# Attention-only steps: ScalarE copies the turned probabilities, VectorE masks their lower half, GpSimd their upper half

## The chip, the cores and the metric

The kernel runs on one core of a Trainium2 chip. A core has TensorE (matmuls, PE in the profile, its weight loads PEld), VectorE (DVE), ScalarE (ACT), GpSimd (POOL), SyncE (SP, which here issues the transfers) and 16 DMA engines. Each engine works through its own queue in order, and queues wait for one another through semaphores. The metric is the time of one execution on the device in microseconds. Three runs of the kernel before took 1298.02, 1302.00 and 1301.99 us, with a median of 1301.99.

## The reference

One layer over 8 blocks of 512 tokens with 256 features, in float32: attention with 16 heads of 16 features, rotary positions and a window of 128 keys, a layer norm, a feed-forward part with a gate, and a second layer norm.

```python
q, k, v = split(x @ Wqkv);  q, k = rope(q), rope(k)
allowed = (dist <= 0) & (dist >= -(128 - 1))
weights = softmax(where(allowed, q @ k.T / sqrt(16), -inf))
x = layernorm(x + (weights @ v) @ Wout)
h = silu(x @ w1.T * s1) * (x @ w2.T * s2)
h = gelu(h @ h1.T * sh1);  h = gelu(h @ h2.T * sh2)
out = layernorm(x + h @ w3.T * s3)
```

## The kernel before

All matrix work is done in three passes of high and low halves of the numbers. Every block of 512 tokens is cut into 16 steps: 4 groups of 4 heads, and in a group 4 tiles of 128 queries. Step T computes the scores of tile T (`scores`, L775), for which a query tile meets its own 128 keys and the 128 before them.

A tile then travels through the engines over several steps. ScalarE copies the half of the scores that belongs to the tile's own keys (`copy_scores`, L1042), VectorE puts the other half over it where the window asks for it and takes the minimum (`merge`, L1303, L1307). One step later ScalarE takes the exponentials with their sums (`exponentials`, L1052), two steps later VectorE inverts the sums (L1327) and GpSimd, named POOL, multiplies (`normalise`, L1671). Three steps later TensorE turns the tile with four transposes into the bank `ps_probT` (`prob_transpose`, L787), and VectorE copies it under two masks into `probT` (`masks`): the lower part goes to the tile's own keys (L1317), the upper one to those before (L1319). Four steps later TensorE weighs V with `probT` (`weigh`, L800), for all four tiles of a group at once, in the group's last step.

```python
op = dve.copy_predicated(probT[i][:, :, 0:P], lower_s[:].unsqueeze(1).broadcast_to([P, GH, P]), turned)
if i > 0:
    op = dve.copy_predicated(probT[i - 1][:, :, P:2 * P],
```

The bank `ps_probT` is single: the transposes of a tile wait until both masks of the tile before are done.

Between these stand the projections of the next block, which share one bank, `ps_misc`, in a fixed order: Q and K halves A and B (L692), V in two halves (L701, copied out by ScalarE's `stage_v`, L1028), the output projection P (L712) and N, the turning of the normalised rows (L755). The tables at the head of the file set their steps (`QK_A`, `V_STEP`, ...). Each waits until the one before has been read.

Steps 0 to 23 hold attention alone, since the feed-forward part of block 0 starts at step `FFN_AT` = 24; in them TensorE gets three matmuls without use (`warm`, L869) in a step that has no projection. At step 21 comes the output projection of block 0, at 21 and 22 its residual and statistics on VectorE (`residual`, L1342 to L1354) and the inverse deviation on POOL (L1654 to L1665), at 22 the scaling (L1361), at 23 N and its copies on ScalarE (L1068) and VectorE (L1368); then the first feed-forward matmul (L862) may start. From step 24 to 151 every step has three pieces of feed-forward matmuls beside attention. The last part, some 440 us, has none of the changed code.

The order on each engine is written out: one loop over the steps T for each engine, whose calls stand in the order in which they are to be issued. In the attention-only steps TensorE's order is scores, transposes, weighing, projections or warming matmuls. ScalarE's is copies of scores, exponentials, V copy, and then the rest.

Of the kernel before, what the change touches and what calls it, by code (L numbers as in the profile page):

```python
# [7 lines left out]
ALU = mybir.AluOpType  # L8
# [31 lines left out]
QK_A = (6 - 16, 13 - 16)  # L40
# [13 lines left out]
WARM_FIRST, WARM_STEP = 14, 3  # L54
# [9 lines left out]
FFN_AT = 24  # L64
STEP_PIECES = 3
# [136 lines left out]
def build(nc, x, xT, wqkv, wout, wffn, wh2, w3, s1, s2, sh1, sh2, s3, cos, sin, lower, upper, bias, ident, out):  # L202
    x_v = x.rearrange("(b t p) d -> b p t d", b=NB, t=NT)
    out_v = out.rearrange("(b t p) d -> b p t d", b=NB, t=NT)
    with ExitStack() as ctx:
# [89 lines left out]
        half0 = sb("half0", [P, 2, TB])  # L295
        assert cursor[0] <= zone_h0_end
# [59 lines left out]
        exp_done, probT_done, mask_done = sem("exp_done"), sem("probT_done"), sem("mask_done")  # L356
        head_done, head_read = sem("head_done"), sem("head_read")
# [35 lines left out]
        def qk_count(g):  # L393

            return 64 * (g // NQK + 1) + (16 * MOVES - 64 if g % NQK < WHOLE else 0)

# [285 lines left out]
        def _(pe):  # L682
# [96 lines left out]
            def prob_transpose(T):  # L779

                pe.wait_ge(prob_ready, T + 1)
                if T == 0:
                    pe.wait_ge(v_ready, 2)
                else:
                    pe.wait_ge(mask_done, T)
                for c in range(GH):
                    mm = pe.transpose(ps_probT[:, c * P:(c + 1) * P], prob[T % NPROB][:, c, :], ident_s[:, :])  # L787
                mm.then_inc(probT_done, 1)
# [17 lines left out]
            def weigh_behind(T):  # L806

                b, s = divmod(T, STEPS)
                i = s % NT
                if i < NT - 1:  # L810
                    return
                pe.wait_ge(mask_done, T + 1)
                for j in range(NT):
                    weigh(b, s // NT, j)
# [81 lines left out]
            for T in range(STEP_END):  # L896
# [3 lines left out]
                if LAG_WEIGH <= T < STEPS * NB + LAG_WEIGH and b >= 0:  # L900
                    weigh_behind(T - LAG_WEIGH)
                if LAG_TURN <= T < STEPS * NB + LAG_TURN:
                    prob_transpose(T - LAG_TURN)
                if LAG_WEIGH <= T and b < 0:
                    weigh_behind(T - LAG_WEIGH)
# [3 lines left out]
                if T < FFN_AT and not late and not misc_uses(T, True):  # L909
                    warm(ps_ffn[2], wq_hi[:, 0, 0:P], wq_hi[:, 1, 0:TB], WARM_STEP)  # L910
                for i in range(STEP_PIECES):
                    if i == STEP_PIECES - 1 and 0 <= b < NB:
# [3 lines left out]
                    if 0 <= b < NB:  # L916
                        piece(b, STEP_PIECES * f + i)
                for use in late:
                    if not (0 <= b < NB and use[0] in MIDDLE):
# [102 lines left out]
        def _(act):  # L1022
# [22 lines left out]

            def exponentials(T):
# [30 lines left out]
            def h0_top(b, m):  # L1077

                act.wait_ge(gate_ready, KH * b + m + 1)
                if b == 0:  # L1080
                    act.wait_ge(qk_out, QK_STORES)
                    for g in range(WHOLE):
                        act.wait_ge(qk_in[g], qk_count(g))
                wait_count(act, ffn_done, UNITS * b)
# [110 lines left out]
            for T in range(STEP_END):  # L1195
# [69 lines left out]
        def _(dve):  # L1265
# [190 lines left out]
            for T in range(STEP_END):  # L1456
# [50 lines left out]
                for j in range(NRING, SLOTS):  # L1507
# [105 lines left out]
        def _(pool):  # L1613
# [27 lines left out]
            def weight_bottom(j):  # L1641

                pool.wait_ge(w_hi_ready, j + 1)
                pool.tensor_tensor(ring_lo[j % NRING][:], ring_raw[j % NRING][:], ring_hi[j % NRING][:].bitcast(F32),
                                   ALU.subtract).then_inc(w_split, 1)
# [77 lines left out]
            qk_bottom(0, 1)  # L1723
            for T in range(STEP_END):
# [21 lines left out]
                for j in range(NRING):  # L1746
                    if T == RAW_STEP[j] + 1:
                        weight_bottom(j)
# [88 lines left out]
```

## Time and profile before

| | |
|---|---|
| profiled execution | 1299.93 us |
| its span | 1298.1 us |
| busy in the span: PE / DVE / ACT / POOL | 1252.5 / 813.5 / 646.5 / 514.8 us |
| attention-only steps, 19.58 to 118.70 us: PE busy | 80.20 of 99.12 us, mean granted clock 0.85 |
| there: DVE / ACT / POOL busy | 74.84 / 59.35 / 49.48 us |

The span runs from the first to the last instruction; the execution is 1.8 us longer. "Busy" counts the time in which an engine has an instruction in work. The granted clock is the share of 2.4 GHz that TensorE got; it has two levels, 1.00 and 0.50 (2.4 and 1.2 GHz), and a mean between them says how long each held.

### The profile page before, as it was taken

What the parts mean: (1) busy time and instruction counts of PE and PEld (TensorE: products, weight loads), DVE (VectorE), ACT (ScalarE), POOL (GpSimd) and SP (SyncE); (2) the same over time, 40 slices, a digit from 0 to 9 for tenths busy, and PEclk for the clock granted to TensorE, in tenths of its full rate; (3) what the DMA queues carried; (4) which work ended last, traced back from release to release, by engine and by line L of the source; (5) the groups of instructions that cost most, each with busy time, mean ns of one, the idle gap of its engine ahead of it and who ended that gap; (6) DMA issues with size and microseconds to landing.
All of it is one profiled execution on the core that took longest, in us unless ns stands there. A gap on an engine that the chain in (4) does not pass through costs nothing.

```text
span 1298.1 us, 21683 instructions
## 1 busy us (share of the span) xinstructions
PE 1252.5 (96%) x7219; PEld 1004.3 (77%) x7219; DVE 813.5 (63%) x1508; ACT 646.5 (50%) x1858; POOL 514.8 (40%) x540
## 2 busy tenths in 40 slices
PE   9878999999999999999999999999999999999997
PEld 6546777777777777777777777788888888888886
DVE  5778866854864864674685672418766557557554
ACT  4565654653644654464465461347484373374332
POOL 3464532642542452363264580329735104204201
PEclk8889999999999999999999999999999999999998
DMA  6674898786687688589588967888894674674521
GB/s 166 172 208 110 224 319 281 222 264 205 193 258 240 186 243 269 182 217 303 175 222 284 326 264 252 296 301 301 285 403 171 203 267 163 206 272 155 178 98 49
DMA packets 110382, 296.49 MB, mean 228 GB/s; under 512 B 13376, under 2 KB 22208, under 8 KB 110144
## 3 DMA queue, kind: packets, MB, share of 16 engines
q1 hardware_dynamic: 110176, 294.98, 70.6%
q8 instruction: 58, 0.95, 0.3%
q14 instruction: 52, 0.43, 0.1%
q10 hardware_dynamic: 96, 0.13, 0.1%
HBM read 205.93 MB, written 80.22 MB: 220 GB/s over the span
## 4 chain that ended last, share of the span: by engine, by line
PE 88%; DVE 3%; DMA 3%; SPq 2%; ACT 2%; issue 1%; POOL 1%; ACTq 0%; DVEq 0%; POOLq 0%
PE bank L862 37%; PE bank L1001 23%; PE bank L935 7%; PE bank L787 5%; PE bank L775 4%; PE bank L800 4%; PE bank L692 3%; PE bank L712 2%; PE bank L701 2%; DMA ring_raw<-in_wffn 1%; DMA ring_lo<-w_lo_d 1%; ACT prob L1052 1%; PE bank L869 1%; PE bank L755 0%; PE bank L976 0%
## 5 line engine op out<-in xcount | busy, mean ns | idle before, releaser
L1001 PE MATMUL bank<-op_hi,wc 128*128 128x512 f32 x880 | 281.4, 390 | 0.0
L1671 POOL TENSOR_TENSOR prob<-prob,inv 128x512 f32<-128x512 f32 x128 | 133.3, 1042 | 227.6 <-DVE inv L1327 227.5
L862 PE MATMUL bank<-h_hi,ring_hi 128*128 128x512 f32 x512 | 207.5, 405 | 2.8 <-DVE ring_lo L1396 1.7
L862 PE MATMUL bank<-h_hi,ring_lo 128*128 128x512 f32 x512 | 200.7, 392 | 0.0
L862 PE MATMUL bank<-h_lo,ring_hi 128*128 128x512 f32 x512 | 200.2, 391 | 0.0
L1052 ACT ACTIVATE prob<-merged_s,low 128x128 f32<-128x128 f32 x512 | 198.4, 398 | 0.0
L1001 PEld LDWEIGHTS bank<-op_hi,wc 128*128 128x128 f32 x880 | 165.4, 188 | 33.4
L1042 ACT ACTIVATE merged_s<-bank 128x256 f32<-128x256 f32 x192 | 63.2, 381 | 250.3 <-PE bank L775 250.1
L1001 PE MATMUL bank<-op_lo,wc 128*128 128x512 f32 x440 | 171.9, 391 | 0.0
L1405 DVE TENSOR_TENSOR op_lo<-r,op_hi 128x512 fp32r<-128x512 f32 x112 | 96.8, 868 | 48.7 <-ACT op_hi L1133 48.4
L1303 DVE COPY_PREDICATED merged_s<-take_s,bank 128x256 f32<-128x256 uint8 x192 | 74.0, 438 | 75.2 <-ACT merged_s L1042 73.9
L862 PEld LDWEIGHTS bank<-h_hi,ring_hi 128*128 128x128 f32 x512 | 96.9, 189 | 22.5 <-DVE ring_lo L1396 2.7
L862 PEld LDWEIGHTS bank<-h_hi,ring_lo 128*128 128x128 f32 x512 | 96.6, 189 | 21.5
L862 PEld LDWEIGHTS bank<-h_lo,ring_hi 128*128 128x128 f32 x512 | 97.0, 189 | 17.9
L1638 POOL TENSOR_TENSOR h_lo<-h_s,h_hi 128x512 fp32r<-128x512 f32 x64 | 82.3, 1297 | 68.4 <-ACT h_hi L1085 68.2
L1133 ACT ACTIVATE op_hi<-r 128x512 fp32r<-128x512 f32 x112 | 67.5, 619 | 82.0 <-PE bank L1001 79.0
L862 PE MATMUL bank<-bx_hi,ring_hi 128*128 128x512 f32 x256 | 103.9, 406 | 0.8 <-DVE bx_lo L1368 0.4
L1317 DVE COPY_PREDICATED probT<-lower_s,bank 128x512 f32<-128x512 uint8 x128 | 93.9, 734 | 15.6 <-PE bank L787 12.7
L1052 ACT ACTIVATION_READ_ACCUMULATOR prob<-merged_s,low 128x1 f32 x512 | 101.0, 197 | 0.0
L862 PE MATMUL bank<-bx_hi,ring_lo 128*128 128x512 f32 x256 | 100.0, 391 | 0.0
L862 PE MATMUL bank<-bx_lo,ring_hi 128*128 128x512 f32 x256 | 99.6, 389 | 0.0
L787 PE MATMUL bank<-ident_s,prob 128*128 128x128 f32 x512 | 85.5, 290 | 13.6 <-DVE probT L1319 9.5
(143 smaller groups left out, 2500.6 us busy)
## 6 DMA issues: line engine op xcount, KB each, us to landing
ring_hi<-w_hi_d SPq DMA_DIRECT2D x84, 512.0 KB, 5.6
ring_lo<-w_lo_d SPq DMA_DIRECT2D x84, 512.0 KB, 7.5
wc<-wc_d SPq DMA_DIRECT2D x84, 512.0 KB, 3.7
qk_s<-qk_d SPq DMA_DIRECT2D x120, 192.0 KB, 7.1
h_d<-h_s SPq DMA_DIRECT2D x64, 256.0 KB, 5.6
r<-h_d SPq DMA_DIRECT2D x64, 256.0 KB, 6.1
qk_d<-qk_hi SPq DMA_DIRECT2D x28, 512.0 KB, 6.0
wc_d<-wc SPq DMA_DIRECT2D x28, 512.0 KB, 5.7
```

Source lines behind the costliest of these rows:

```text
L787: mm = pe.transpose(ps_probT[:, c * P:(c + 1) * P], prob[T % NPROB][:, c, :], ident_s[:, :])
L862: mm = pe.matmul(acc[:, :], w, a, start=(first and n == 0), stop=(last and n == 2))
L935: mm = pe.matmul(ps_y[b % 2][t // 2][:, (t % 2) * D:(t % 2 + 1) * D], a, w, start=(u % KH == 0 and t % 2 == 0 and n == 0), stop=(u % KH == ...
L1001: mm = pe.matmul(ps_tile[m][:, :], wt, a, start=(o in OPENS and kk == 0 and n == 0), stop=(kk == QK - 1 and n == 2), skip_group_check=True)
L1042: act.activation(merged_s[T % 2][:, r::2, :], ps_score[r][:, :].rearrange("p (h n) -> p h n", h=2)[:, :, P:2 * P], ACT.Copy).then_inc(copi ...
L1052: a = act.activation(prob[T % NPROB][:, c, :], merged_s[T % 2][:, c, :], ACT.Exp, bias=low[T % 2][:, c:c + 1], scale=-1.0, accum_out=total ...
L1133: act.activation(op_hi[O % NOP][:, kk, :], source[o][:, kk, :], ACT.Copy).then_inc(op_high, 1)
L1303: dve.copy_predicated(dst, take_s[:].unsqueeze(1).broadcast_to([P, 2, P]), src).then_inc(merged, 1)
L1317: op = dve.copy_predicated(probT[i][:, :, 0:P], lower_s[:].unsqueeze(1).broadcast_to([P, GH, P]), turned)
L1405: dve.tensor_tensor(op_lo[O % NOP][:, kk, :], source[o][:, kk, :], op_hi[O % NOP][:, kk, :].bitcast(F32), ALU.subtract).then_inc(op_split, 1)
L1638: pool.tensor_tensor(h0_lo[:, m, :], h0_s[m % 2][:], h0_hi[:, m, :].bitcast(F32), ALU.subtract).then_inc(h0_split, 1)
L1671: pool.tensor_tensor(p[:], p[:], inv[T % 2][:].unsqueeze(2).broadcast_to([P, GH, P]), ALU.mult).then_inc(prob_ready, 1)
```

## The change

In steps below 24, ScalarE copies the turned tile from the bank into one of two SBUF tiles, `turned_s` (`copy_turned`), between its score copies and its exponentials. The transposes wait for this copy instead of the masks. VectorE masks the lower part from `turned_s`; POOL writes the upper part as a product of `turned_s` with the mask in float (`upper_mask`). On TensorE the projections or warming matmuls of such a step stand ahead of the transposes; five warming matmuls take the place of three; and a tile's share of the weighing comes as soon as its masks are done, in three steps, not all in the last. In all steps, those with feed-forward pieces too, ScalarE's V copy stands ahead of the exponentials, and the second A projection comes at step 12 of 16, not 13. Three splits of weights (`weight_bottom`) move from POOL to VectorE, at steps 8, 13 and 18.

```diff
-QK_A = (6 - 16, 13 - 16)
+QK_A = (6 - 16, 12 - 16)
-WARM_FIRST, WARM_STEP = 14, 3
+WARM_FIRST, WARM_STEP = 14, 5
+COPIED = FFN_AT - LAG_TURN
...
             def prob_transpose(T):
-                    pe.wait_ge(mask_done, T)
+                    pe.wait_ge(*((turned_ready, T) if T <= COPIED else (mask_done, T)))
...
             def weigh_behind(T):
-                if i < NT - 1:
-                    return
-                pe.wait_ge(mask_done, T + 1)
-                for j in range(NT):
+                if T + LAG_WEIGH < FFN_AT:
+                    tiles = ((), (0,), (1,), (2, 3))[i]
+                else:
+                    tiles = range(NT) if i == NT - 1 else ()
+                if tiles:
+                    pe.wait_ge(mask_done, T + 1)
+                    if T < COPIED:
+                        pe.wait_ge(upper_done, uppers(T))
+                for j in tiles:
                     weigh(b, s // NT, j)
...
+            def attention_step(T):
+                scores(T)
+                uses = misc_uses(T, True) + misc_uses(T, False)
+                for use in uses:
+                    misc(*use)
+                if not uses:
+                    warm(ps_ffn[2], wq_hi[:, 0, 0:P], wq_hi[:, 1, 0:TB], WARM_STEP)
+                if T >= LAG_TURN:
+                    prob_transpose(T - LAG_TURN)
+                if T >= LAG_WEIGH:
+                    weigh_behind(T - LAG_WEIGH)
...
+            def copy_turned(T):
+                act.wait_ge(probT_done, T + 1)
+                if T > 1:
+                    act.wait_ge(mask_done, T - 1)
+                    act.wait_ge(upper_done, uppers(T - 2))
+                act.activation(turned_s[T % 2][:], ps_probT[:, :].rearrange("p (c n) -> p c n", c=GH),
+                               ACT.Copy).then_inc(turned_ready, 1)
...
-                if 1 <= T < STEPS * NB + 1:
-                    exponentials(T - 1)
                 for n in range(2):
                     a = att_block(T, V_STEP[n] + 1)
                     if a is not None and a > 0:
                         act.wait_ge(misc_done, MISC_NO["V", a, n] + 1)
                         stage_v(a, n, ps_misc)
+                if LAG_TURN <= T < FFN_AT:
+                    copy_turned(T - LAG_TURN)
+                if 1 <= T < STEPS * NB + 1:
+                    exponentials(T - 1)
...
             def masks(T):
+                if T < COPIED:
+                    dve.wait_ge(turned_ready, T + 1)
+                    wait_count(dve, head_done, NT * (g - 1) + i + 1)
+                    dve.nop(nofuse=True)
+                    dve.copy_predicated(probT[i][:, :, 0:P], lower_s[:].unsqueeze(1).broadcast_to([P, GH, P]),
+                                        turned_s[T % 2][:]).then_inc(mask_done, 1)
+                    return
...
+            def upper_mask(T):
+                g, i = T // NT, T % NT
+                if i == 0:
+                    return
+                pool.wait_ge(turned_ready, T + 1)
+                wait_count(pool, head_done, NT * (g - 1) + i)
+                pool.tensor_tensor(probT[i - 1][:, :, P:2 * P], turned_s[T % 2][:],
+                                   upper_f[:].unsqueeze(1).broadcast_to([P, GH, P]), ALU.mult).then_inc(upper_done, 1)
...
                     normalise(T - LAG_NORM)
+                if LAG_TURN <= T < FFN_AT:
+                    upper_mask(T - LAG_TURN)
```

ScalarE's queue at steps 36 and 37, in the feed-forward part, before: `v_s` is the V copy, `merged_s` the score copy, `prob` the exponentials.

```order
L1052 ACTIVATE prob_102,total_111<-merged_s_100,low_109 128x128 x4
L1028 ACTIVATE v_s_98<-bank 128x512
L1095 ACTIVATE h_s_81<-bank 128x512
L1042 ACTIVATE merged_s_100<-bank 128x2x128 x2
L1052 ACTIVATE prob_103,total_110<-merged_s_99,low_108 128x128 x4
L1028 ACTIVATE v_s_98<-bank 128x512
```

The same steps after:

```order
L1052 ACTIVATE v_s_98<-bank 128x512
L1085 ACTIVATE prob_102,total_111<-merged_s_100,low_109 128x128 x4
L1130 ACTIVATE h_s_81<-bank 128x512
L1066 ACTIVATE merged_s_100<-bank 128x2x128 x2
L1052 ACTIVATE v_s_98<-bank 128x512
L1085 ACTIVATE prob_103,total_110<-merged_s_99,low_108 128x128 x4
```

Each of the two V copies has moved from behind a set of exponentials to ahead of it.

TensorE's queue at steps 23 and 24, before: `qk_s` are scores, `ident_s,prob` the transposes, `probT` the weighing, `ident_s,x_s` is N, and L862 the first feed-forward matmul.

```order
L775 MATMUL bank<-qk_s_96 128x256 x4
L787 MATMUL bank<-ident_s,prob_103 128x128 x4
L800 MATMUL bank<-probT_104,v_s_98 32x256 x4
L800 MATMUL bank<-probT_105,v_s_98 32x256 x4
L800 MATMUL bank<-probT_106,v_s_98 32x256 x4
L800 MATMUL bank<-probT_107,v_s_98 32x128 x4
L755 MATMUL bank<-ident_s,x_s 128x128 x8
L775 MATMUL bank<-qk_s_94 128x256 x4
L787 MATMUL bank<-ident_s,prob_101 128x128 x4
L862 MATMUL bank<-bx_hi,ring_hi_66 128x512
```

After:

```order
L783 MATMUL bank<-qk_s_96 128x256 x4
L763 MATMUL bank<-ident_s,x_s 128x128 x8
L795 MATMUL bank<-ident_s,prob_103 128x128 x4
L808 MATMUL bank<-probT_106,v_s_98 32x256 x4
L808 MATMUL bank<-probT_107,v_s_98 32x128 x4
L783 MATMUL bank<-qk_s_94 128x256 x4
L795 MATMUL bank<-ident_s,prob_101 128x128 x4
L875 MATMUL bank<-bx_hi,ring_hi_66 128x512
```

N has moved from behind the transposes and the weighing to ahead of them, and half of the weighing has left the step.

## Rows read from the trace of the kernel before

**Rows 1.** Windows: length, busy us (count) PE, PEld, DVE, ACT, POOL; PEclk, DMA, GB/s

```profile
27.13:100.85 73.72, 59.25 (x395) 39.96 (x394) 54.90 (x118) 45.60 (x186) 39.20 (x30) 0.83 0.69 196
...
210.00:790.00 580.00, 570.23 (x3498) 444.16 (x3497) 377.33 (x776) 296.78 (x1058) 253.57 (x256) 0.99 0.77 239
```

**Rows 2.** PE's waits, 118.7 to 860 us: total us, times, longest

```profile
PE bank L712 <- ACT v_s L1028: 11.0, 5, 2.2
```

**Rows 3.** Timeline of one such wait: start, length, engine, line, tiles, [idle before]

```profile
304.41 0.66 PE L787 MATMUL bank<-ident_s,prob 128*128 128x128 f32 x4
...
305.06 0.40 ACT L1052 ACTIVATE prob<-merged_s,low 128x128 f32<-128x128 f32 x1
...
306.60 0.61 ACT L1028 ACTIVATE v_s<-bank 128x512 f32<-128x512 f32 x1
...
307.26 0.38 PE L712 MATMUL bank<-wo_hi,attT_hi 128*128 128x256 f32 x1 [2.19 <-ACT v_s L1028]
```

**Rows 4.** Window of PE, 20 us long: length, busy (count), PEclk, DMA, GB/s

```profile
300.00:320.00 20.00, 17.81 (x96) 0.91 0.51 159
```

**Rows 5.** PE's waits, 19 to 119 us

```profile
PE bank L787 <- DVE probT L1319: 9.5, 8, 2.1
```

**Rows 6.** Single lines: count, least/median/longest ns, first and last start

```profile
L1317 DVE COPY_PREDICATED probT<-lower_s,bank x128: 715/732/757, 31.1 to 793.3; 128x512 f32<-128x512 uint8 x128
...
L1671 POOL TENSOR_TENSOR prob<-prob,inv x128: 1033/1042/1055, 27.7 to 784.6; 128x512 f32<-128x512 f32 x128
...
L1638 POOL TENSOR_TENSOR h_lo<-h_s,h_hi x64: 1286/1297/1313, 128.4 to 849.5; 128x512 fp32r<-128x512 f32 x64
...
L1028 ACT ACTIVATE v_s<-bank x16: 610/614/633, 19.0 to 619.5; 128x512 f32<-128x512 f32 x16
...
L1644 POOL TENSOR_TENSOR ring_lo<-ring_raw,ring_hi x3: 2352/2362/2367, 52.2 to 92.4; 128x1024 fp32r<-128x1024 f32 x3
...
L1396 DVE TENSOR_TENSOR ring_lo<-ring_raw,ring_hi x9: 1195/1220/2582, 141.2 to 206.8; 128x1024 fp32r<-128x1024 f32 x9
```

**Rows 7.** PE early: timeline, then windows with PEclk

```profile
15.64 3.36 PE L869 MATMUL bank<-wq_hi 128*128 128x512 f32 x14
...
27.13 2.08 PE L775 MATMUL bank<-qk_s 16*128 16x256 f32 x8
...
32.75 2.08 PE L775 MATMUL bank<-qk_s 16*128 16x256 f32 x8
...
23.00:26.00 3.00, 2.89 (x12) 0.78 0.54 98
...
38.00:41.00 3.00, 3.00 (x20) 0.95 1.07 220
```

**Rows 8.** Timeline, output projection of block 0 to the first feed-forward matmul

```profile
104.14 0.39 PE L712 MATMUL bank<-wo_hi,attT_hi 128*128 128x256 f32 x1 [2.07 <-ACT v_s L1028]
...
105.88 0.69 DVE L1342 TENSOR_TENSOR x_s<-bank,x_s 128x512 f32<-128x512 f32 x1 [1.26 <-PE bank L712]
...
107.20 0.50 PE L775 MATMUL bank<-qk_s 48*128 48x256 f32 x4
...
107.88 0.22 POOL L1654 TENSOR_SCALAR vareps<-meanvar 128x2 f32<-128x2 f32 x1 [5.41 <-DVE meanvar L1354]
...
110.02 1.04 POOL L1671 TENSOR_TENSOR prob<-prob,inv 128x512 f32<-128x512 f32 x1
...
113.44 0.73 DVE L1361 TENSOR_SCALAR x_s<-x_s,meanvar,rstd 128x256 f32<-128x256 f32 x2 [0.72 <-POOL rstd L1665]
...
115.48 1.72 PE L755 MATMUL bank<-ident_s,x_s 128*128 128x128 f32 x8
...
116.64 1.20 ACT L1068 ACTIVATE bx_hi<-bank 128x512 fp32r<-128x512 f32 x2 [3.83 <-PE bank L755]
...
118.70 0.50 PE L862 MATMUL bank<-bx_hi,ring_hi 128*128 128x512 f32 x1 [0.45 <-DVE bx_lo L1368]
```

**Rows 9.** The subtraction of two SBUF tiles on VectorE, L1405

```profile
L1405 DVE TENSOR_TENSOR op_lo<-r,op_hi x112: 675/691/1783, 860.7 to 1247.1; 128x512 fp32r<-128x512 f32 x112
```

More of the change, by code:

```diff
@@ L295, in build @@
         half0 = sb("half0", [P, 2, TB])
+        turned_s = [sb(f"turned_s{i}", [P, GH, P]) for i in range(2)]
         assert cursor[0] <= zone_h0_end
@@ L356, in build @@
         exp_done, probT_done, mask_done = sem("exp_done"), sem("probT_done"), sem("mask_done")
+        turned_ready, upper_done = sem("turned_ready"), sem("upper_done")
         head_done, head_read = sem("head_done"), sem("head_read")
@@ L395, in qk_count, with uppers @@
             return 64 * (g // NQK + 1) + (16 * MOVES - 64 if g % NQK < WHOLE else 0)
+        def uppers(T):
+            return (NT - 1) * (T // NT) + T % NT
         def halves_made(b, hf):
@@ L894, in _ @@
             pe.wait_ge(rope_read, 4)
-            for T in range(STEP_END):
+            def attention_step(T):
[9 more added lines that the diff above has]
+                    weigh_behind(T - LAG_WEIGH)
+            for T in range(FFN_AT):
+                attention_step(T)
+            for T in range(FFN_AT, STEP_END):
                 if T < STEPS * NB:
@@ L899, in _ @@
                 b, f = divmod(T - FFN_AT, STEPS)
-                if LAG_WEIGH <= T < STEPS * NB + LAG_WEIGH and b >= 0:
+                if T < STEPS * NB + LAG_WEIGH:
                     weigh_behind(T - LAG_WEIGH)
-                if LAG_TURN <= T < STEPS * NB + LAG_TURN:
+                if T < STEPS * NB + LAG_TURN:
                     prob_transpose(T - LAG_TURN)
-                if LAG_WEIGH <= T and b < 0:
-                    weigh_behind(T - LAG_WEIGH)
                 for use in misc_uses(T, True):
@@ L908, in _ @@
                 late = misc_uses(T, False)
-                if T < FFN_AT and not late and not misc_uses(T, True):
-                    warm(ps_ffn[2], wq_hi[:, 0, 0:P], wq_hi[:, 1, 0:TB], WARM_STEP)
                 for i in range(STEP_PIECES):
-                    if i == STEP_PIECES - 1 and 0 <= b < NB:
+                    if i == STEP_PIECES - 1 and b < NB:
                         for use in late:
@@ L915, in _ @@
                                 misc(*use)
-                    if 0 <= b < NB:
+                    if b < NB:
                         piece(b, STEP_PIECES * f + i)
                 for use in late:
-                    if not (0 <= b < NB and use[0] in MIDDLE):
+                    if not (b < NB and use[0] in MIDDLE):
                         misc(*use)
@@ L1083, in h0_top @@
                         act.wait_ge(qk_in[g], qk_count(g))
+                    act.wait_ge(mask_done, COPIED)
+                    act.wait_ge(upper_done, uppers(COPIED - 1))
                 wait_count(act, ffn_done, UNITS * b)
@@ L1506, in _ @@
                     x_top(1)
-                for j in range(NRING, SLOTS):
+                for j in range(SLOTS):
                     if T == RAW_STEP[j] + 1:
@@ L1639, in h0_bottom @@
                                    ALU.subtract).then_inc(h0_split, 1)
[L1641 to L1645, printed above, removed]
+            def upper_mask(T):
[6 more added lines that the diff above has]
+                                   upper_f[:].unsqueeze(1).broadcast_to([P, GH, P]), ALU.mult).then_inc(upper_done, 1)
             def inverse_deviation(b, pair, mv, mean_sem, step, ready):
@@ L1723, in _ @@
             qk_bottom(0, 1)
+            pool.wait_ge(const_in, 16 * N_CONST)
             for T in range(STEP_END):
@@ L1745, in _ @@
                         qk_bottom(a, hf)
-                for j in range(NRING):
-                    if T == RAW_STEP[j] + 1:
-                        weight_bottom(j)
                 if T == 1:
```

## Prediction

> **What bounds the kernel now.** I read the windows by stage first. From 210 to 790 us TensorE is busy for 570.23 of 580 us, and no other engine comes near that; in the stretch of steps 3 to 20 (27.13 to 100.85 us), which hold attention alone, it is busy for 59.25 of 73.72 us [rows 1]. So the kernel has two regimes. In the long one anything that does not remove TensorE's own idle time is hidden. In the attention-only steps four engines hand a step's tile round, and the path changes engine every microsecond.
>
> Then I asked what TensorE waits for. In the feed-forward steps one wait stands out: the output projection waits for ScalarE's copy of V, 5 times, 11.0 us in all [rows 2]. One of them, instruction by instruction: the transposes start at 304.41, ScalarE's exponentials at 305.06, and its V copy only at 306.60, so the projection starts at 307.26 after 2.19 us of idling [rows 3]. The granted clock then drops: its mean is 0.91 over that stretch of 20 us, and there are two such stretches, 300 to 320 and 500 to 520; 0.09 of 20 us is 1.8 us of lost TensorE time in each [rows 4]. In the attention-only steps the largest wait of TensorE is that of the transposes for VectorE's upper mask, 9.5 us in 8 waits [rows 5].
>
> **The change, part by part.** All sums are made against the profiled execution, 1299.93 us with a span of 1298.1; the median of the three runs shown is 1301.99, 2.06 above it.
>
> V copy ahead of the exponentials. The new place of the V copy in ScalarE's queue holds for every step, not for the attention-only ones alone. In the wait shown, the copy moves from 306.60 to 305.06, 1.54 us earlier, and the projection with it; 0.65 of the 2.19 us remain. Five times 1.54 is 7.7 us, all of it on TensorE's path, since nothing else holds the projection there. What goes behind the V copy is one set of exponentials, 0.61 us later, whose reader is three steps away. With 0.65 us of idling I expect no drop of the clock: 2 x 1.8 = 3.6 us more. Bounds: 0 to 3.6.
>
> Turned probabilities. Per attention-only step ScalarE gains a copy of 128x512 out of PSUM; the nearest row is the V copy, 0.61 us [rows 6]. VectorE loses the upper mask, about 0.73 like the lower one, in 15 of the steps; POOL gains it as a product, between the 1.04 of the normalisation (one broadcast operand) and the 1.30 of the h0 split (two full ones); I take 1.17 [rows 6]. The transposes now wait for ScalarE's copy, not for two masks: the 9.5 us of rows 5 go. What is late next is ScalarE: its exponentials of a step now stand behind the copy, which stands behind the transposes, which stand behind the projections of that step. At steps 4 and 20 TensorE must wait for a V copy that comes after turned copy, exponentials and V copy, 0.61 + 1.54 + 0.61 = 2.76 us; TensorE meanwhile has only the next scores, 1.04 us (half of the 2.08 that they take at half clock [rows 7]). That is 1.7 us twice, 3.4 us. The 13 steps without a projection get two more warming matmuls each, 26 x 3.36/14 = 6.2 us [rows 7], on TensorE, which in those steps no longer waits for the masks. Sum for the steps up to 20: -9.5 + 3.4 + 6.2 = +0.1.
>
> Three splits of weights move from POOL (2.36 us each) to VectorE (1.22, up to 2.58) [rows 6]; each stands last in its step, and VectorE is busy for 54.90 of 73.72 us [rows 1], so I cost them at nothing. If that cover is gone, 3 x 1.2 us. The second projection of Q/K a step earlier moves work within the feed-forward block, where VectorE is busy for 377 of 580 us: nothing. Splitting the weighting over three steps costs no matmul: nothing by itself.
>
> The end of the attention-only steps. Here the new order costs. Before, from the start of the output projection (104.14) to the first feed-forward matmul (118.70) took 14.56 us [rows 8]. After, step 21 to 24 become one chain: both halves of the projection 3.06 (104.14 to 107.20); the transposes that now follow, 0.66; turned copy 0.61; lower mask 0.73, since VectorE has the mask ahead of the residual; residual and statistics 2.00 (105.88 to 107.88); inverse deviation on POOL 2.14 (107.88 to 110.02); normalisation 1.04; upper mask 1.17; the second inverse deviation, 2.14 again; scaling 0.73; turning x1 1.72; transposes 0.66; turned copy 0.5 until the next can start; exponentials 1.54; the copies of x1 and VectorE's remainder 2.06 (116.64 to 118.70). That is 20.8, and ten handovers of 0.05 to 0.1 us (the V copy of rows 3 ends at 307.21, the projection starts at 307.26) make 21.5. So +6.9 us. Before, the transposes, masks and exponentials of those steps ran ahead of the projection and beside it. TensorE idles for over 3 us twice in this chain, and the feed-forward then starts at half clock; the nearest price is the 1.8 us of rows 4. Bounds 0 and 3.6.
>
> One rule of the chip bears on the masks. VectorE's lower mask has so far one operand in PSUM, and its 128 records lie between 715 and 757 ns; the subtraction of two SBUF operands lies between 675 and 1783 ns [rows 6, 9]. From now on the mask reads both operands from SBUF, so its price lies between 0.72 and 0.73 + 1.04 = 1.77; I take 0.73, as VectorE has slack in all steps but 21. The Trainium skill, page "SBUF — State Buffer", section "Who interferes with whom", says that a VectorE instruction with two SBUF inputs and a GpSimd instruction that reads SBUF share a read interface and that the later one waits for the whole of the other. By that rule mask and upper mask, released by the same copy, collide in every step, and the chain of step 21 gets 1.04 us longer; the spread in rows 9 agrees with it. The sum would then be -1.5.
>
> Sum: +0.1 + 6.9 + 1.8 - 7.7 - 3.6 = -2.5 us, 1297.4 against the profiled execution and 1299.5 against the median. I take the middle, 1298.5.
>
> **Rivals.** A, faster: the warming matmuls hold the clock. The granted clock falls in 23 to 26 us and is back only in 38 to 41 [rows 7]; step 3, from 27.13 to 32.75, takes 5.62 us at half clock. At full clock it needs half of its 2.08 of scores and of the rest, some 3.2. With five warming matmuls a step instead of three ahead of it, the clock may stay up: 2 x 2.4 for steps 3 and 4 and 1.2 for step 2, 6.0 us; total -8.5, about 1292.5. For it: 14 warming matmuls in a row took 0.24 us each, full clock. Against it: the new wait of 1.7 us at step 4 stands right behind.
>
> B, slower: the clock falls behind that wait. TensorE idles before the V projection of step 4, half clock follows, and steps 5 to 7, which still have the double scores and now five warming matmuls, are TensorE's own: 2.08 of scores and 10 x 0.24 of warming, 4.48 us, instead of half of it, 2.24 us more each, 6.7 us; total +4.2, and with the mask of step 21 at 1.77 us +5.2, about 1306. It decides if the clock is under 0.7 on the mean of 30 to 45 us. For it: rows 7 show that this stretch does not come back by itself for 13 us.
>
> C, not what it says: the new queue order brings no gain in the feed-forward block because the projection there has another wait right behind (the head's transfer). Then the 7.7 and 3.6 go and the time is +8.8, 1310. Against it: no other releaser is named in five waits.
>
> **How the numbers follow.** Forecast 0.42, A 0.30, B 0.24, C 0.04. 0.3% is 3.9 us, about what a measurement of this kernel tells from no change. The forecast's own range, from the bounds of clock and mask, is 1294 to 1303. Faster is A: 0.31 with the edge of the forecast; slower B and C: 0.28; the rest 0.41. For 8 in 10 the range runs from A less the remaining clock, 1289, to B, 1308.
>
> **What would show it.** Right: V waits of 0.6 to 0.7 us before the output projection in the feed-forward steps, clock 1.00 around them; about 21 us from the first output projection to the first feed-forward matmul; TensorE idle before the V projections of steps 4 and 20. Wrong: a mask chain that still ends last in the steps up to 20 (then the 9.5 us are not gone); a first feed-forward matmul before 115 us, which would mean that the steps up to 20 gained far more than waits; or lower masks of 1.7 us with VectorE never idle, which would make VectorE the bound there.

## The result and the profile after

The changed kernel takes 1304.16 us (median of 20 runs, 1301.64 to 1306.98), the kernel before 1299.99 us beside it (20 runs). The ratio is 1.0032 with a 95% interval of 1.0022 to 1.0042: slower, by 0.2 to 0.4%. Forecast were 1298.5 us and no measurable difference. The profiled execution has a span of 1302.6 us against 1298.1.

The two spans fall into three parts, by the start of the first output projection and of the first feed-forward matmul:

| part | before, us | after, us | moved | forecast |
|---|---|---|---|---|
| to the first output projection ("body") | 104.14 | 108.30 | +4.2 | +0.1 |
| from there to the first feed-forward matmul ("end") | 14.56 | 25.51 | +10.95 | +6.9 |
| the rest | 1179.4 | 1168.8 | -10.6 | -11.3, and +1.8 for a start at half clock |

The gain came as forecast. The attention-only steps gave back more than all of it.

**The gain.** TensorE's waits for the V copy from 140 to 1290 us answer to [rows 2]: total us, times, longest.

```profile
PE bank L720 <- ACT v_s L1052: 3.4, 5, 0.7
```

11.0 us in five waits have become 3.4 in five. One of them, to be held against [rows 3] (start, length, engine, line, tiles, idle before):

```profile
317.42 0.66 PE L795 MATMUL bank<-ident_s,prob 128*128 128x128 f32 x4
...
318.07 0.63 ACT L1052 ACTIVATE v_s<-bank 128x512 f32<-128x512 f32 x1
...
318.75 0.39 PE L720 MATMUL bank<-wo_hi,attT_hi 128*128 128x256 f32 x1 [0.67 <-ACT v_s L1052]
```

The copy starts as the transposes end, and 0.67 of 2.19 us remain. The windows answer to [rows 1] and [rows 4] (length, busy us and count of PE, PEld, DVE, ACT, POOL, then granted clock, DMA share, GB/s):

```profile
27.21:104.73 77.52, 63.10 (x415) 43.45 (x414) 63.68 (x107) 53.31 (x197) 52.43 (x39) 0.89 0.65 184
210.00:790.00 580.00, 576.18 (x3553) 449.72 (x3553) 384.76 (x792) 302.15 (x1074) 257.57 (x264) 1.00 0.78 245
300.00:320.00 20.00, 19.33 (x136) 15.55 (x136) 8.49 (x19) 8.54 (x33) 3.13 (x3) 1.00 0.96 276
```

The clock of the stretch from 300 to 320 us has gone from 0.91 to 1.00, and TensorE's idle time from 210 to 790 us from 9.8 to 3.8 us. In steps 3 to 20 VectorE is busy for 63.7 us with 107 instructions, where it needed 54.9 for 118: fewer instructions, more time. POOL has gone from 39.2 to 52.4 us.

**The loss in the body.** TensorE's wait of 9.5 us for the upper mask [rows 5] is gone, as forecast, but ScalarE now waits for TensorE. ScalarE's waits, 25 to 135 us:

```profile
ACT turned_s L1076 <- PE bank L795: 38.5, 16, 8.3
```

The turned copy is the first thing of its step behind the score and V copies, it waits for the transposes, and the exponentials stand behind it. Step 4 on the timeline:

```profile
29.69 0.69 DVE L1344 TENSOR_REDUCE low<-merged_s 128x4 f32<-128x512 f32 x1
...
32.91 0.61 ACT L1052 ACTIVATE v_s<-bank 128x512 f32<-128x512 f32 x1
...
33.57 0.58 PE L709 MATMUL bank<-wq_hi,xT_hi 128*128 128x256 f32 x1 [1.67 <-ACT v_s L1052]
...
36.30 0.68 PE L795 MATMUL bank<-ident_s,prob 128*128 128x128 f32 x4
...
36.91 1.13 PE L783 MATMUL bank<-qk_s 16*128 16x256 f32 x8
37.01 0.60 ACT L1076 ACTIVATE turned_s<-bank 128x512 f32<-128x512 f32 x1 [3.50 <-PE bank L795]
37.51 0.39 ACT L1085 ACTIVATE prob<-merged_s,low 128x128 f32<-128x128 f32 x1
```

These exponentials belong to tile 3, whose minima (L1344) are there at 30.38, and ScalarE has nothing to do after its V copy, which ends at 33.52. They start at 37.51, because the copy ahead of them waits until TensorE has done its V projection and, behind that, the transposes. At all 21 copies the minima were there before ScalarE was free. From then to the first exponential it is 48 us in all, 31 of them in the body and 17 at the end; the copies themselves are some 10 of the 48.

**The masks.** The two masks are released by the same copy. Single lines: count, least, median and longest ns, first and last start:

```profile
L1354 DVE COPY_PREDICATED probT<-lower_s,turned_s x21: 723/1447/2428, 31.6 to 130.6; 128x512 f32<-128x512 uint8 x21
...
L1692 POOL TENSOR_TENSOR probT<-turned_s,upper_f x15: 1266/1280/2249, 37.7 to 120.9; 128x512 f32<-128x512 f32 x15
```

The lower mask took 715 to 757 ns out of PSUM [rows 6]; half of those that read the copy take 1.45 us and more, 13.7 us too much in all (28.9 less 21 x 0.725). One pair:

```profile
69.59 1.30 POOL L1692 TENSOR_TENSOR probT<-turned_s,upper_f 128x512 f32<-128x512 f32 x1 [0.42 <-ACT turned_s L1076]
...
69.64 1.83 DVE L1354 COPY_PREDICATED probT<-lower_s,turned_s 128x512 f32<-128x512 uint8 x1 [0.33 <-ACT turned_s L1076]
```

POOL's upper mask ends at 70.89, and VectorE's mask 0.58 us after that: it did most of its work after POOL's, not beside it. This is what the Trainium skill, page "SBUF — State Buffer", section "Who interferes with whom", says of a VectorE instruction with two SBUF inputs beside a GpSimd instruction that reads SBUF; the trace agrees. POOL's longest upper mask, 2.25 us from 98.19, shows it the other way round: it started beside one of the weight splits that moved to VectorE, which ran from 97.32 to 99.31. The longest lower masks, 2.21 and 2.43 us, stand beside POOL's other subtractions (88.93 to 91.29 and 94.39 to 96.76), not beside an upper mask.

**The loss at the end.** The same stretch as [rows 8]:

```profile
108.30 0.58 PE L720 MATMUL bank<-wo_hi,attT_hi 128*128 128x256 f32 x1 [3.06 <-ACT v_s L1052]
...
113.32 0.60 ACT L1076 ACTIVATE turned_s<-bank 128x512 f32<-128x512 f32 x1 [5.07 <-PE bank L795]
...
114.04 1.80 DVE L1354 COPY_PREDICATED probT<-lower_s,turned_s 128x512 f32<-128x512 uint8 x1 [5.00 <-ACT turned_s L1076]
...
115.74 0.67 DVE L1386 TENSOR_TENSOR x_s<-bank,x_s 128x512 f32<-128x512 f32 x1
...
116.47 0.50 PE L700 MATMUL bank<-xT_hi,wq_hi 128*128 128x512 f32 x1 [2.19 <-DVE x_s L1386]
...
119.88 1.04 POOL L1719 TENSOR_TENSOR prob<-prob,inv 128x512 f32<-128x512 f32 x1
...
120.87 1.72 POOL L1692 TENSOR_TENSOR probT<-turned_s,upper_f 128x512 f32<-128x512 f32 x1
...
121.40 1.66 DVE L1405 TENSOR_SCALAR x_s<-x_s,meanvar,rstd 128x256 f32<-128x256 f32 x2
...
122.68 0.22 POOL L1702 TENSOR_SCALAR vareps<-meanvar 128x2 f32<-128x2 f32 x1
...
124.91 0.73 DVE L1405 TENSOR_SCALAR x_s<-x_s,meanvar,rstd 128x256 f32<-128x256 f32 x2 [1.85 <-POOL rstd L1713]
...
125.65 0.66 DVE L1307 TENSOR_TENSOR rope_p<-bank,cos_s 128x512 f32<-128x512 f32 x1
...
126.96 1.97 PE L763 MATMUL bank<-ident_s,x_s 128*128 128x128 f32 x8 [6.42 <-DVE rope_q L1308]
...
131.85 1.06 ACT L1101 ACTIVATE bx_hi<-bank 128x512 fp32r<-128x512 f32 x2
...
132.47 1.29 DVE L1412 TENSOR_TENSOR bx_lo<-bank,bx_hi 128x512 fp32r<-128x512 f32 x2 [1.18 <-ACT bx_hi L1101]
...
133.81 0.50 PE L875 MATMUL bank<-bx_hi,ring_hi 128*128 128x512 f32 x1 [1.23 <-DVE bx_lo L1412]
```

It is the chain that the prediction wrote down, with many links longer. After 3.06 us of waiting the first output projection runs at half clock (0.21 us from matmul to matmul until 111.45, then 0.12); its two halves take 4.38 us, where they took 3.06. The mask of step 21 takes 1.80 us, and the residual waits for it. Between the two inverse deviations POOL has a normalisation and an upper mask, 2.76 us. Turning x1 waits 6.42 us, the last 1.3 of it for the rotation of the next block's Q (its bank is the one that x1 is turned into). From 122 to 131 us the granted clock is 0.50, so turning x1 and the transposes take 1.97 and 1.06 us, where the prediction had 1.72 and 0.66.

### The profile page after: what moved, and what is told of

It is laid out like the page before. It is cut to its first block, busy times and chain, and to the rows that moved or that the text cites. A ratio compares the mean times of both kernels' runs of the same rounds, so it can differ in the third digit from the quotient of the medians.

```text
span 1302.6 us, 21811 instructions
## 1 busy us (share of the span) xinstructions
PE 1254.4 (96%) x7245; PEld 1007.4 (77%) x7245; DVE 824.3 (63%) x1496; ACT 657.5 (50%) x1879; POOL 531.8 (41%) x552
## 4 chain that ended last, share of the span: by engine, by line
PE 83%; DMA 3%; POOL 2%; SPq 1%; DVE 1%; ACT 1%; issue 1%; DVEq 0%; ACTq 0%; POOLq 0%
PE bank L875 36%; PE bank L1025 23%; PE bank L959 7%; PE bank L795 4%; PE bank L808 3%; PE bank L783 3%; PE bank L700 2%; PE bank L720 2%; DMA ring_lo<-w_lo_d 1%; DMA ring_raw<-in_wffn 1%; PE bank L709 1%; DMA attT_lo<-head_lo 1%; PE bank L763 1%; PE bank L1000 0%; POOL probT L1692 0%
## 5 line engine op out<-in xcount | busy, mean ns | idle before, releaser
L1702 POOL TENSOR_SCALAR vareps<-cmeanvar 128x2 f32<-128x2 f32 x16 | 5.7, 355 | 225.8 <-DVE cmeanvar L1398 225.7
L1025 PEld LDWEIGHTS bank<-op_lo,wc 128*128 128x128 f32 x440 | 82.8, 188 | 15.1
```

The source lines that it names most:

```text
L1025: mm = pe.matmul(ps_tile[m][:, :], wt, a, start=(o in OPENS and kk == 0 and n == 0), stop=(kk == QK - 1 and n == 2), skip_group_check=True)
```

## The experiments

All times are medians of 4 to 12 executions (20 for the first two rows), the ratios are to the kernel before, run beside them on the same chip (1300.93 us for runs 1 to 4, 1302.34 for 5 to 8, 1300.83 for 9 to 12). "Body", "end" and "rest" are the three parts above, from the one profiled execution of each (that of run 4, 1315.27 us, lies 5 us above its median, that of run 3, 1291.07 us, 3 us below). Executions of one kernel differ by 1 to 8 us, so one or two microseconds in a part mean little.

| run | us | ratio, 95% | body | end | rest |
|---|---|---|---|---|---|
| before | 1299.99 | | 104.14 | 14.56 | 1179.4 |
| after | 1304.16 | 1.0032 (1.0022 to 1.0042) | 108.30 | 25.51 | 1168.8 |
| 1 before, V copy ahead | 1285.44 | 0.9884 (0.9864 to 0.9904) | 101.21 | 14.53 | 1168.2 |
| 2 after, lower mask out of PSUM | 1302.11 | 1.0007 (0.9995 to 1.0019) | 108.28 | 24.69 | 1168.3 |
| 3 after, old scheme from step 19 | 1294.20 | 0.9949 (0.9931 to 0.9966) | 107.26 | 14.69 | 1167.4 |
| 4 after, three warming matmuls | 1309.95 | 1.0076 (1.0056 to 1.0097) | 116.60 | 25.56 | 1171.3 |
| 5 after, TensorE's old order | 1292.64 | 0.9927 (0.9908 to 0.9946) | 104.24 | 16.91 | 1169.7 |
| 6 after, no copies | 1284.11 | 0.9862 (0.9844 to 0.9881) | 93.19 | 21.36 | 1168.6 |
| 7 run 1, five warming matmuls | 1280.09 | 0.9832 (0.9815 to 0.9849) | 94.75 | 14.52 | 1168.0 |
| 8 after, exponentials ahead | 1295.44 | 0.9949 (0.9932 to 0.9966) | 101.99 | 22.76 | 1168.9 |
| 9 run 6, old order from step 20 | 1278.68 | 0.9831 (0.9808 to 0.9855) | 94.08 | 14.56 | 1167.2 |
| 10 run 1, eight warming matmuls | 1284.53 | 0.9882 (0.9859 to 0.9906) | 99.71 | 14.58 | 1167.6 |
| 11 after, upper mask on VectorE | 1303.51 | 1.0023 (1.0009 to 1.0037) | 106.94 | 24.18 | 1169.1 |
| 12 run 11, exponentials ahead | 1290.97 | 0.9930 (0.9909 to 0.9952) | 99.11 | 21.37 | 1166.8 |

**Run 1, the V copy alone.** In the kernel before:

```
@@ ScalarE, each step
-                if 1 <= T < STEPS * NB + 1:
-                    exponentials(T - 1)
                 for n in range(2):
                     ...
                         stage_v(a, n, ps_misc)
+                if 1 <= T < STEPS * NB + 1:
+                    exponentials(T - 1)
```

> The kernel before with one edit alone: ScalarE's V copy stands ahead of the exponentials in every step. Theory (the whole gain of the change is this edit, its whole loss lies in the attention-only steps): the stretch up to the first feed-forward matmul stays at 118.7 us, and the rest shrinks as in the changed kernel, from 1179.4 to about 1168.8 us; 10.6 us less, some 1289, ratio 0.992. Rival (part of the 10.6 us came from the three weight splits moved to VectorE or from the second projection of Q/K one step earlier): only the predicted 5 x 1.54 = 7.7 us without the clock, or less; ratio 0.994 to 0.997.

1285.44 us: the whole gain is this edit, and more. The rest shrinks by 11.2 us, as in the changed kernel. The body shrinks too, by 2.9: the first output projection, which waited 2.07 us for the V copy [rows 8], has in this run

```profile
PE bank L712 <- DMA attT_lo<-head_lo: 0.4, 1, 0.4
```

The rival falls; the weight splits and the earlier Q/K projection are not needed for it.

**Run 2, the shared reading.** The lower mask reads PSUM, at its place:

```
-                    pe.wait_ge(*((turned_ready, T) if T <= COPIED else (mask_done, T)))
+                    pe.wait_ge(mask_done, T)
...
-                                        turned_s[T % 2][:]).then_inc(mask_done, 1)
+                                        ps_probT[:, :].rearrange("p (c n) -> p c n", c=GH)).then_inc(mask_done, 1)
```

> The changed kernel, but VectorE's lower mask reads the turned probabilities from PSUM again (at the same place and after the same copy), so that only POOL's upper mask reads the copy; the next transposes wait for the mask. Theory (VectorE and POOL hold each other up when both read SBUF: 21 lower masks took 28.9 us where 21 x 0.725 = 15.2 would do): the masks take 0.73 us again, VectorE loses 13.7 us of work up to the first feed-forward matmul, and since it was busy for 66 of 81 us there, about half of that comes off the path: output projection 3 to 5 us earlier, the end of the attention-only steps 2 us shorter, ratio to the kernel before 0.996 to 0.999. Rival (the stretched masks lie in VectorE's slack, and the loss is the handover by copy and the idle TensorE at its lower clock): masks 0.73 us too, but the time stays within 1 us of the changed kernel, ratio 1.003.

The masks are short again, all 21 of them:

```profile
L1354 DVE COPY_PREDICATED probT<-lower_s,bank x21: 726/736/745, 31.3 to 129.7; 128x512 f32<-128x512 uint8 x21
```

The body did not move (108.28), the end moved by 0.8 us. The ratio, 1.0007, lies 2.5 thousandths, some 3 us, under that of the changed kernel, with intervals that just part. So the stretching is real and comes with the second SBUF operand, but of its 13.7 us some 3 at most were on the path; what the transposes' new wait for the masks could hide is 0.2 us of TensorE's waits. The body says the rival; the ratio lies between the theory (0.996 to 0.999) and the rival (1.003).

**Run 3, the old scheme from step 19 on**: COPIED is 16, step-by-step weighing ends with tile 15, and the new order of TensorE covers steps 0 to 18.

```
-COPIED = FFN_AT - LAG_TURN
+COPIED = 16
+TURNED = COPIED + LAG_TURN
...
-            for T in range(FFN_AT):
+            for T in range(TURNED):
                 attention_step(T)
```

> The changed kernel with the new scheme for steps 3 to 18 alone (tiles 0 to 15); from step 19 on transposes, weighing, projections and masks stand in the old order, with both masks on VectorE out of PSUM. Theory (most of the loss is the end of the attention-only steps, where the projections wait behind masks and copies): from output projection to the first feed-forward matmul 14.5 to 16 us instead of 25.5, and the output projection starts no later than in the changed kernel (108.3); total 10 us below the changed kernel, some 1294, ratio 0.995. Rival (what is late has been made late in the steps before, and the end only shows it, as by TensorE's lower clock): the end stays above 20 us, total 1300 or more.

As the theory said: the end is 14.69 us, the total 1294.2. The loss at the end is made there, by the order and the copies from step 19 on, and not carried in; runs 5 and 6 part the two. It is still 8.8 us slower than run 1 by the medians and 5.4 by the spans, all of that in the body (107.26 against 101.21).

**Run 4, three warming matmuls** in the changed kernel (`WARM_STEP` 5 to 3).

> The changed kernel with three warming matmuls again instead of five in each attention-only step without a projection. The prediction's sum has them at 6.2 us on TensorE; its rival A has them holding the clock. Theory (they hold the clock early, which is why steps 3 and 4 became faster, and fill waits otherwise): clock down again in 23 to 41 us, the output projection 1 to 4 us later, ratio to the kernel before 1.003 to 1.006. Rival (they cost what the sum says): output projection 4 to 6 us earlier, ratio 0.998 to 1.000.

5.7 us slower than the changed kernel by the ratios (0.0044 x 1301). The theory's direction holds, with a cost above its 1.003 to 1.006, and the prediction's +6.2 us had the wrong sign. The windows (length, busy TensorE, clock, DMA share, GB/s), first of the changed kernel,

```profile
23.00:26.00 3.00, 3.00 (x18) 1.00 0.53 96
26.00:29.00 3.00, 2.61 (x15) 1.00 0.99 228
29.00:32.00 3.00, 2.90 (x24) 1.00 0.91 251
```

and then of this run:

```profile
23.00:26.00 3.00, 3.00 (x11) 0.50 0.58 108
26.00:29.00 3.00, 3.00 (x11) 0.50 1.00 228
29.00:32.00 3.00, 3.00 (x15) 0.50 0.85 239
```

TensorE is busy all the time in run 4, and no less than in the changed kernel; at 0.50 it does 11 instructions from 23 to 26 us where the other does 18, and 15 from 29 to 32 where the other does 24.

**Runs 5 and 6 split the change in two.** Run 5 keeps the copies and puts TensorE's transposes and weighing ahead of projections and warming again:

```
             def attention_step(T):
                 scores(T)
+                if T >= LAG_TURN:
+                    prob_transpose(T - LAG_TURN)
+                if T >= LAG_WEIGH:
+                    weigh_behind(T - LAG_WEIGH)
                 uses = misc_uses(T, True) + misc_uses(T, False)
                 ...
-                if T >= LAG_TURN:
-                    prob_transpose(T - LAG_TURN)
-                if T >= LAG_WEIGH:
-                    weigh_behind(T - LAG_WEIGH)
```

> The changed kernel with its copies, masks and piecewise weighing, but TensorE's order in steps 0 to 23 as before: transposes and weighing ahead of projections and warming matmuls. Theory A (the order is what costs: behind projections and warming the transposes come late, ScalarE's copy waits for them, 38.5 us in all, and its exponentials wait behind the copy): output projection no later than 105, its way to the first feed-forward matmul 15 to 18 us instead of 25.5, total 1290 to 1295. Theory B (the way through ScalarE, VectorE and POOL is what costs, in any order): total stays at 1301 to 1306.

Run 6 keeps the order and takes the copies out; VectorE makes both masks out of PSUM:

```
-COPIED = FFN_AT - LAG_TURN
+COPIED = 0
...
-                if LAG_TURN <= T < FFN_AT:
-                    copy_turned(T - LAG_TURN)
...
-                if LAG_TURN <= T < FFN_AT:
-                    upper_mask(T - LAG_TURN)
```

> The changed kernel without its copies: TensorE's new order, piecewise weighing, five warming matmuls and V copy stay, but VectorE makes both masks out of PSUM as before, and the transposes wait for them. Theory A (the order costs): total stays within 4 us of the changed kernel, 1300 to 1308. Theory B (the copies cost): total 1290 to 1295, the end of the attention-only steps below 18 us.

Both kernels are far below the changed one, so neither theory holds alone: run 5 has the time that theory A asked for, run 6 is faster than theory B asked for, but its end is longer than B's 18 us. Without copies the order costs nothing in the body: 93.19 us, against 94.75 in run 7, which has the old order, the V copy ahead and five warming matmuls too. The first output projection of run 6:

```profile
93.19 0.36 PE L720 MATMUL bank<-wo_hi,attT_hi 128*128 128x256 f32 x1 [1.64 <-DMA attT_lo<-head_lo]
```

The order costs 6.8 us at the end (21.36 against 14.52). With copies and the old order the body is 104.24, 9.5 us more than in run 7. With both it is 108.30, and the end 25.5. The wait of 9.5 us for the upper mask [rows 5] goes by the order alone; run 6 has left of it

```profile
PE bank L795 <- DVE probT L1360: 2.1, 4, 1.4
```

with no copy at all. In run 5 ScalarE's wait for the transposes is

```profile
ACT turned_s L1076 <- PE bank L795: 10.3, 11, 2.8
```

against 38.5 us in the changed kernel: the copy is dear behind late transposes.

**Run 7, five warming matmuls** in run 1 (`WARM_STEP` 3 to 5).

> The kernel before with the V copy ahead of the exponentials and five warming matmuls a step instead of three. Theory (two more matmuls a step hold TensorE's clock, as they do in the changed kernel, where three instead of five cost 5.8 us): 4 to 6 us below the kernel with the V copy alone (1285.4), some 1280, ratio 0.984; granted clock 1.00 in 23 to 38 us. Rival (in the old order they stand on the path, 26 x 0.24 = 6.2 us): 1288 to 1292.

1280.09, under run 1 by 5.4 us by the medians (the theory's figure) and 6.8 by the ratios. The clock reads 1.00 in each window of 3 us from 20 to 41. **Run 10** has eight:

> The kernel before with the V copy ahead and eight warming matmuls a step. Theory (five already hold the granted clock at 1.00 in nearly all of the attention-only steps, so more only stand on the path where no wait hides them, 3 x 13 x 0.24 = 9.4 us, of which 11.7 us of TensorE's waits hide the larger part): 1280 to 1286. Rival (more of them still raise the clock): 1275 to 1279.

1284.53: 4.4 us back by the medians, 6.5 by the ratios, which leaves it level with run 1 (0.9882 and 0.9884). Of three, five and eight, five is the best.

**Run 8, the exponentials ahead of the copy** in the changed kernel:

```
-                if LAG_TURN <= T < FFN_AT:
-                    copy_turned(T - LAG_TURN)
                 if 1 <= T < STEPS * NB + 1:
                     exponentials(T - 1)
+                if LAG_TURN <= T < FFN_AT:
+                    copy_turned(T - LAG_TURN)
```

> The changed kernel with ScalarE's exponentials ahead of its turned copy in the attention-only steps. Theory (the exponentials are late only because they stand behind a copy that waits for the transposes, 38.5 us of idle ScalarE): body 4 us shorter, some 1298 to 1300. Rival (the copy, 1.54 us later, now holds the masks and the next transposes): as slow as the changed kernel or slower, 1304 to 1310.

1295.44, 9.0 us less by the spans and 10.8 by the ratios (1.0032 to 0.9949), more than the theory asked: 6.3 us in the body, 2.75 at the end, though the copy itself now stands later. ScalarE's wait is down to

```profile
ACT turned_s L1076 <- PE bank L795: 20.5, 11, 7.1
```

So the place of the copy in ScalarE's queue is the largest cost that a single edit of these runs takes away.

**Runs 11 and 12, whose is the rest?** Run 11 lets VectorE make the upper mask from the copy as well:

```
-                if LAG_TURN <= T < FFN_AT:
-                    upper_mask(T - LAG_TURN)
...
+                    if i > 0:
+                        op = dve.copy_predicated(probT[i - 1][:, :, P:2 * P],
+                                            upper_s[:].unsqueeze(1).broadcast_to([P, GH, P]),
+                                            turned_s[T % 2][:])
+                    op.then_inc(mask_done, 1)
```

> The changed kernel with the upper mask on VectorE too, both out of the copy; POOL is left as before. Theory C (POOL's share costs: upper masks of 1.28 us ahead of the normalisations and of the inverse deviations, and the lower masks that wait beside them): output projection at 100 to 104 instead of 108.3, the end 22 us or less, total 1294 to 1299. Theory D (the cost is the hand-over by ScalarE's copy, whoever masks): total 1301 to 1306.

1303.51: theory D, no measurable difference to the changed kernel (the intervals overlap). The lower masks, still with both operands in SBUF, are mostly short here:

```profile
L1350 DVE COPY_PREDICATED probT<-lower_s,turned_s x21: 722/740/1637, 31.3 to 127.9; 128x512 f32<-128x512 uint8 x21
```

So it was mostly POOL's upper mask that stretched them. Run 12 adds the edit of run 8:

> The kernel of the eleventh run with ScalarE's exponentials ahead of its turned copy as in the eighth. If POOL's share and the blocked exponentials are two costs, they add: some 8.7 us below the eleventh run, 1287 to 1291, and what is left above the order alone (1284.1) is the copy itself. If they are one cost seen twice: no better than the eighth run, 1294 to 1296.

1290.97, in the range for two costs that add, but only some 2.5 us under run 8 by the ratios (intervals 0.9909 to 0.9952 and 0.9932 to 0.9966 overlap, so POOL's share is not shown beyond doubt). What is left above run 6 is 8.8 us by the ratios (0.0068 x 1301) and 4.2 by the spans, in the body alone (99.11 against 93.19; the ends are 21.37 and 21.36). That is the hand-over by ScalarE's copy and what hangs on it; no run parts it further.

**Run 9, the best of it**: run 6 with the old order from step 20 on.

```
+TURNED = 20
...
-                if T + LAG_WEIGH < FFN_AT:
+                if T < 16:
                     tiles = ((), (0,), (1,), (2, 3))[i]
...
-            for T in range(FFN_AT):
+            for T in range(TURNED):
                 attention_step(T)
```

> The kernel of the sixth run (new order on TensorE, no copies, five warming matmuls, V copy ahead) with the old order from step 20 on. Theory (the new order is free in the body and costs 5 us only where projections meet the residual and x1 at the end, 19.75 us from output projection to feed-forward against 14.5 in the old order): the end is 14 to 16 us, total 1278 to 1281, no slower than the best so far (1280.1). Rival (the old order's end needs its earlier steps in old order too, or the gap moves ahead of the output projection): 1283 to 1286.

1278.68 us, ratio 0.9831: 1.7% below the kernel before, 2.0% below the changed one, and not told apart from run 7 (0.9832). The end is 14.56 us and the body 94.08, 0.9 more than in run 6, so the theory holds. (Its 19.75 us for the end of run 6 counts from a later matmul of the projection; from the first it is 21.36, and the order costs 6.8 us there, not 5.) For a kernel to keep, run 7 says the same with two edits, a moved line and a number.

## Why the prediction was wrong

- **V copy, -7.7 and -3.6: right.** The waits went from 11.0 to 3.4 us (7.6). The clock loss in the two stretches, 3.4 us from 118.7 us on if the clock's shortfall is added up in windows of 10 us, is gone too; run 1's feed-forward part gained 11.2. What the sum left out is the same wait in step 21, 2.07 us before the first output projection: the changed kernel brought a longer one there (3.06, the copy behind score copy and exponentials), run 1 gained it.
- **The failed step is the sum for the steps up to 20, "+0.1"**, and in it the price of the turned copy, which the sentence "What is late next is ScalarE" names and then counts at two places only, the V waits of steps 4 and 20 (1.7 each; measured 1.67 and 0.8). But the exponentials stand behind the copy in every step, and the copy behind late transposes: 48 us of held-up exponentials, where run 8 gives back 6.3 in the body and 2.75 at the end. Nor is their reader "three steps away": VectorE inverts the sums of the set before these at 33.04, 0.13 us after the set has ended. The start of the first output projection, part by part: 104.14 before, 101.21 with the V copy ahead (run 1), 94.75 with five warming matmuls (run 7), 93.19 with the new order and all else but the copies (run 6), 108.30 with the copies and their masks. The copies cost 15.1 us of body, where the sum had 3.4.
- **-9.5 for the transposes' waits: the waits went, but not through the copies, and not with their time.** Run 6 has all but 2.1 us of them gone without a copy. And run 7 still has 7.7 us of them, yet its body is only 1.6 us longer than that of run 6: where these waits went, most of their length did not come back.
- **+6.2 for the warming matmuls: wrong sign.** They are worth -5.4 to -6.8 us (run 7) and -5.7 (run 4). Rival A had this right, clock 1.00 from 20 to 32 us and step 3 at 3.56 us where it gave 3.2 (half of its 5.62 would be 2.81); its 6.0 us are what the runs show. Its total missed because the body and the end lost more than that.
- **End, +6.9: mechanism right, too small.** 10.95 us: 6.8 come with the order (run 6 against run 7; run 9, with the old order from step 20, has 14.56), 4.15 more with the copies. The chain lacked the rotation of 1.3 us ahead of turning x1 (the kernel before had it there too, from 114.26 us to 115.43), masks at 1.72 to 1.80 us and the half clock inside it (4.38 instead of 3.06 for the projection, 1.97 instead of 1.72 for turning x1, 1.06 instead of 0.66 for the transposes behind). It had put the price of the clock at the feed-forward's start alone (+1.8), where little of it fell: the clock is 0.83 from 131 to 134 us and 1.00 after.
- **Mask from SBUF, 0.73 taken: the high end, 1.77, was near the truth** for ten of the 21 masks (1.70 to 2.43 us). On the path it was worth 0 in the body and about 1 us at the end by run 2's trace, 3 us by its ratio. The rule of the Trainium skill that the prediction weighed gave +1.04 for step 21, where the mask took 1.07 more.
- **Weight splits and Q/K at 12, priced at nothing**: no run tells them apart; what they cost is inside the figures of runs 5 and 6.
- **Rival B** came nearest in time (1306), but not by its mechanism: its condition was a clock under 0.7 in 30 to 45 us, and it was 0.89 (before: 0.72). The clock did fall behind the wait of step 4, to 0.67 and 0.76 from 32 to 38 us, and was back at 38. **Rival C** is out: the feed-forward part gained.

What stays open: of the copies' 15.1 us of body, run 8 takes back 6.3 and run 12 a further 2.9; the other 5.9 are parted by no run. And in run 5, 9.5 us of body against run 7 are for the copies, the masks on two engines and the step-by-step weighing together; its TensorE waits name POOL's normalisation (6.4 us) and both masks (3.6 and 2.9), but no run parts them in that order.

## What to carry to other kernels

Moving work to an engine with idle time puts a new wait into that engine's queue: ask what stands behind it and whether that was ready, in every step and not only where a known wait appears. When a change bundles several edits, price each alone against the profile; here two edits (V copy ahead, five warming matmuls) are worth 22 us (run 7) and the rest costs 26. A sum of waits is not a gain: 5.6 us less of the transposes' waits brought 1.6 us at most (run 6 against run 7). And price a chain at a change of phase at the slow clock as well: here it was 0.50 from 122 to 131 us, inside the chain.

## What the runs showed of the hardware

- A VectorE copy under a mask takes 726 to 745 ns with one SBUF and one PSUM operand while POOL works beside it (run 2). With both in SBUF it takes 723 to 2428 ns in the changed kernel and 719 to 2693 in run 5, and a median of 740 once POOL has no upper masks (run 11): beside POOL's, one waits for most or all of the other (1.83 us against POOL's 1.30 and its own 0.72). Freed of it, the kernel gained 3 us at most of 13.7, as the pair was seldom on the path.
- Busy time alone did not hold the clock. From 23 to 26 us TensorE was busy for 3.00 of 3 us in the changed kernel and in run 4, at a granted clock of 1.00 with five warming matmuls a step and 0.50 with three. Run 4's clock fell at 22 us (0.99 from 20 to 22, 0.50 from 22 to 23). Neither kernel had idled since its first scores, which waited 0.60 and 0.57 us for a transfer: up to there the two differ in the matmuls between the scores, not in idle time. What in that work decides is not shown.
